# A recommender tower on one core: ten tables picked by one-hot instead of seven, ScalarE places rows, packed features

### Which function is being tuned?

```python
e = jnp.stack([tbl_0[ids[:, 0]], tbl_1[ids[:, 1]], ..., tbl_25[ids[:, 25]]], axis=1)  # [2048, 26, 128]
combined = jnp.concatenate([dense[:, None, :], e], axis=1)                            # [2048, 27, 128]
interactions = jnp.einsum('bfd,bgd->bfg', combined, combined)
z = jnp.concatenate([dense, interactions[:, iu, ju]], axis=1)      # iu, ju: upper triangle, 351 pairs
h = jnp.concatenate([z, dense], axis=1)
h = jnp.maximum(h @ W_top1 + b_top1, 0.0)                           # W_top1 [607, 512]
h = jnp.maximum(h @ W_top2 + b_top2, 0.0)                           # W_top2 [512, 256]
return h @ W_top3                                                   # [256, 1]
```

### What does the change do?

The kernel is written anew on the same plan. Ten tables are picked instead of seven, so 16 are fetched instead of 19. In the first pair only six are picked and the other four are fetched once per tile by indirect DMA (`early`); the special treatment of the last pair is gone. Tables come from the host padded to 1024 rows on 128 partitions (before: 125), in three staging slots that the MLP weights take over once all tables are split. ScalarE, not VectorE, copies all transposed rows to `feat`, which is packed to 27 features per sample (before: padded to 32). Picks alternate between two PSUM banks, pairs have a bank of their own, dot products are kept in two copies per tile instead of four. The ids for the one-hots are loaded two tables at a time into one buffer. The order of work on every engine is new, and the last pair's first layer is no longer done in halves.

```diff
-SELECTED = [0, 7, 8, 10, 14, 17, 18]
+SELECTED = [0, 7, 8, 10, 14, 17, 18, 19, 22, 23]
-STAGES = 4
+STAGES = 3
+NE = 4
+N0 = NS - NE
+EARLY = SELECTED[N0:]
-GROUP_SIZES = [4, 4, 4, 4, 2, 1]
+GROUP = 4
+GROUPS = [(S0 + g, S0 + g + GROUP) for g in range(0, NF, GROUP)]
-GRAMS = 4
+GRAMS = 2
+def pick_no(i, o):
+    return o if i == 0 else N0 + (i - 1) * NS + o
...
-        feat = sb("feat", [P, 2, P, SUB], F32)
+        feat = sb("feat", [P, 2, P, F], F32)
-        pick_bank = psum("pick_ps", [P, 512])
+        pick_ps = psum("pick_ps", [P, 2, 512])
+        pairs_ps = psum("pairs_ps", [P, 512])
... (sync)
+            def load_table(o):
+                if o >= STAGES:
+                    sp.wait_ge(low_done, o - STAGES + 1)
+                sp.dma_start(tables_s[o % STAGES], padded[o]).then_inc(table_in[o], 16)
...
+            for o in range(4, NS):
                 load_table(o)
+                if o >= N0 - 1 and o - N0 + 1 < NS // IDS:
+                    k = o - N0 + 1
+                    if k * IDS < N0:
+                        sp.wait_ge(onehot_done, pick_no(0, k * IDS + IDS))
+                    load_ids_b(1, k)
+            sp.wait_ge(low_done, NS)
+            sp.dma_start(weights[0:ZK, 0:ZC * H1].rearrange("k (c n) -> k c n", c=ZC),
+                         w1_pairs.rearrange("(c k) n -> k c n", c=ZC)).then_inc(w1z_in, 16)
+            sp.wait_ge(high_done, NS)
+            for k in range(2):
+                sp.dma_start(w1ab[k], w1_dense[k]).then_inc(w1ab_in, 16)
... (tensor)
+            for o in range(N0):
+                if o < NG + 1:
+                    turn_rows(0, o - 1)
                 pick(0, o)
+            gram_blocks(0, 0)
+            gram_blocks(0, 1)
... (pick(1, 0) to pick(1, 9) between turn_rows(1, *), gram_blocks(1, *), turn_rows(2, *))
+            pe.wait_ge(w1z_in, 16)
+            pe.wait_ge(w1d_done, 1)
+            pe.wait_ge(mlp_in, 64)
+            for i in range(1, NP - 1):
+                t = 2 * i
+                gram_blocks(t, 0)
+                turn_rows(t + 1, 0)
+                gram_blocks(t, 1)
+                turn_pairs(t - 1)
+                pick(i + 1, 0)
+                turn_rows(t + 1, 1)
                 layer1_in_turn(i - 1, 0)
+                pick(i + 1, 1)
                 layer1_in_turn(i - 1, 1)
+                turn_rows(t + 1, 2)
+                pick(i + 1, 2)
                 layer1_in_turn(i - 1, 2)
+                pick(i + 1, 3)
+                turn_rows(t + 1, 3)
                 layer1_in_turn(i - 1, 3)
+                pick(i + 1, 4)
... (the second tile in the same way, with pick(i + 1, 5) to (i + 1, 9) and layer2)
... (vector)
-            def place_rows(i, u, g, first=False):
+            def split_table(o):
+                table = tables_s[o % STAGES]
                 dve.wait_ge(table_in[o], 16)
+                if o > 0:
+                    dve.wait_ge(high_done, o)
+                    dve.wait_ge(low_done, o)
+                dve.tensor_scalar(leading.bitcast(U32), table.bitcast(U32), LEADING, None, ALU.bitwise_and)\
                     .then_inc(leading_done, 1)
                 dve.wait_ge(leading_done, o + 1)
+                dve.tensor_tensor(parts[:, o, 1, :], table, leading, ALU.subtract).then_inc(low_done, 1)
... (scalar)
+            def place_rows(t, g):
+                a, b = (S0 - NE, S0) if g < 0 else GROUPS[g]
+                k = turn_no(t, g)
+                act.wait_ge(turned, k + 1)
+                act.activation(feat[:, t % 2, :, a:b],
+                               turn_ps[:, k % BANKS, :].rearrange("d (s p) -> d p s", p=P), ACT.Copy)\
+                    .then_inc(turn_taken, 1)
```

More of the change, by code:

```diff
@@ L43, with turn_no @@
 QUADS = P // SUB
-ROWS = 1000
 CHUNKS = 8
-CR = ROWS // CHUNKS
 PARTS = 2
 LEADING = 0xFFFFF000
-STAGES = 4
+STAGES = 3
 RING = 3
 NS = len(SELECTED)
-NL = len(LATE)
-NE = NS - NL
 NF = len(FETCHED)
 S0 = 1 + NS
-GROUP_SIZES = [4, 4, 4, 4, 2, 1]
-GROUPS = [(S0 + sum(GROUP_SIZES[:g]), S0 + sum(GROUP_SIZES[:g + 1])) for g in range(len(GROUP_SIZES))]
+NE = 4
[3 more added lines that the diff above has]
+GROUPS = [(S0 + g, S0 + g + GROUP) for g in range(0, NF, GROUP)]
 NG = len(GROUPS)
-assert GROUPS[-1][1] == F
-GRAMS = 4
+assert GROUPS[-1][1] == F and NE == GROUP
+IDS = 2
+BANKS = 2
+GRAMS = 2
 GB = SUB // GRAMS
[L65 to L88, removed]
+def turn_no(t, g):
+    return t * NG + g + min(t + 1, 2)
+def pick_no(i, o):
+    return o if i == 0 else N0 + (i - 1) * NS + o
 def pair_rows():
@@ L128, in tower @@
         ident = sb("ident", [P, P], F32)
[L129 to L134, removed]
+        row_i = sb("row_i", [P, CHUNKS], I32)
+        row_id = sb("row_id", [P, CHUNKS], F32)
+        weights = sb("weights", [P, STAGES * ROW], F32)
+        w1z = weights[0:ZK, 0:ZC * H1].rearrange("k (c n) -> k c n", c=ZC)
+        w1d = weights[:, ZC * H1:(ZC + 1) * H1]
+        w2s = weights[:, (ZC + 1) * H1:(ZC + 1) * H1 + C1 * H2].rearrange("k (c n) -> k c n", c=C1)
+        tables_s = [weights[:, k * ROW:(k + 1) * ROW] for k in range(STAGES)]
         b1s = sb("b1s", [P, C1], F32)
@@ L160, in tower @@
[L160 to L164, removed]
[L165 to L167 removed]
+        y = sb("y", [P, NT], F32)
+        yt = sb("yt", [NT, P], F32)
+        turn_ps = psum("turn_ps", [P, BANKS, 512])
+        gram_ps = psum("gram_ps", [P, GRAMS, 512])
@@ L174, in tower @@
+        ids_b_in = [sem(f"ids_b_in{k}") for k in range(NS // IDS)]
         staged_in = sem("staged_in")
@@ L252, in _ @@
[L252 to L269, removed]
@@ L292, in _ @@
-            load_w2(1)
-            after_rows(1, 0, 3)
             sp.dma_start(w3s[:, :], w3.to_broadcast([P, H2])).then_inc(mlp_in, 16)
             sp.dma_start(b2s[:, :], b2.to_broadcast([P, H2])).then_inc(mlp_in, 16)
[L296 to L302, removed]
+            for i in range(NP):
+                if i + 1 < NP:
+                    sp.wait_ge(staged_taken, 2 * i + 2)
+                    load_dense(i + 1)
+                if i == 0:
+                    sp.wait_ge(turned, turn_no(1, -1) + 1)
+                else:
+                    sp.wait_ge(hidden, i * C1)
+                load_zt(i)
+                if i + 2 < NP:
+                    for k in range(NS // IDS):
+                        sp.wait_ge(onehot_done, pick_no(i + 1, k * IDS + IDS))
+                        load_ids_b(i + 2, k)
@@ L320, in fetch @@
                     .then_inc(landed, 16)
[L322 to L328, removed]
+            for t in range(NT):
+                u = t % 2
+                if t < 2:
+                    pool.wait_ge(ids_in[t], 16)
+                    for n in range(NE):
+                        fetch(early_rows[:, u, n, :], t, NF + n, EARLY[n], early_in[u])
@@ L338, in _ @@
[L338 to L342, removed]
         @block.tensor
         def _(pe):
[L346 to L351, removed]
-                for s in range(a, b):
-                    t = pe.transpose(turn_ps[:, bank, (s - a) * P:(s - a + 1) * P],
-                                     rows[:, u, s - S0, :], ident[:, :])
-                t.then_inc(turned, 1)
@@ L357, in gram_blocks, with turn_rows @@
-            def gram_blocks(i, u, c, last=False):
-                if c == 0:
-                    pe.wait_ge(turn_taken, group_turn(i, u, NG - 1) + (BANKS + 1))
-                    pe.wait_ge(staged_taken, i * 2 + (u + 1))
-                    if last:
-                        pe.wait_ge(late_taken, u + 1)
-                pe.wait_ge(gram_taken, i * (2 * GRAMS) + (u * GRAMS + c + 1))
-                for k in range(GB):
+            def turn_rows(t, g):
+                u, k = t % 2, turn_no(t, g)
+                if g < 0:
+                    pe.wait_ge(early_in[u], 16 * NE)
+                else:
+                    pe.wait_ge(rows_in[u][g], 16 * GROUP * (t // 2 + 1))
+                if k >= BANKS:
+                    pe.wait_ge(turn_taken, k - BANKS + 1)
+                for n in range(GROUP):
+                    source = early_rows[:, u, n, :] if g < 0 else rows[:, u, g * GROUP + n, :]
+                    m = pe.transpose(turn_ps[:, k % BANKS, n * P:(n + 1) * P], source, ident[:, :])
+                m.then_inc(turned, 1)
@@ L371, in gram_blocks, with turn_pairs @@
                 m.then_inc(grammed, 1)
-            def turn_pairs(i, u, last=False):
-                pe.wait_ge(pairs_done, i * 2 + (u + 1))
-                pe.wait_ge(turn_taken, pairs_turn(i, u, last) + 1)
-                flat = pairs[:, u, :, :].rearrange("p k f -> p (k f)")
+            def turn_pairs(t):
+                pe.wait_ge(pairs_done, t + 1)
+                if t > 0:
+                    pe.wait_ge(zt_done, t)
+                flat = pairs[:, t % 2, :, :].rearrange("p k f -> p (k f)")
@@ L387, in pick @@
+                if i <= 1:
+                    pe.wait_ge(high_done, o + 1)
+                    pe.wait_ge(low_done, o + 1)
+                pe.wait_ge(onehot_done, k + 1)
+                if k >= 2:
```

(264 more changed lines are left out.)

509 lines of the change are left out of this document (130 added, 379 removed).

### Where does the old version spend its time?

The page is one execution under the profiler, slowest core; times in us unless marked ns, Lnnn a source line. Parts: engine busy times, 40 slices in busy tenths (PEclk is TensorE's granted clock), DMA queues, the critical chain, the costliest instruction groups (busy, mean ns, idle before and its releaser), DMA issues.

```text
span 415.2 us, 13014 instructions
## 1 busy us (share of the span) xinstructions
PE 314.9 (76%) x5733; PEld 277.6 (67%) x5733; DVE 256.7 (62%) x657; ACT 99.3 (24%) x184; POOL 295.8 (71%) x315
## 2 busy tenths in 40 slices
PE   0146568897999894989949896889939697777776
PEld 0046567786898784868838775778838586656576
DVE  3058757985976793578735794478736586344242
ACT  1013315115122411152101411042201521402021
POOL 6777777777777777777777777777777777777500
PEclk9999867998999998799969999699978999969899
DMA  5654455762254226322462216422472222222200
GB/s 114 113 172 156 152 132 142 191 117 80 58 105 102 66 58 122 83 59 66 85 124 53 67 52 113 97 53 65 83 118 61 68 57 67 53 58 53 58 3 1
DMA packets 22140, 36.10 MB, mean 87 GB/s; under 512 B 5714, under 2 KB 15674, under 8 KB 22084
## 3 DMA queue, kind: packets, MB, share of 16 engines
q0 software_dynamic: 9856, 20.20, 24.2%
q1 hardware_dynamic: 12228, 15.06, 12.0%
HBM read 35.24 MB, written 0.01 MB: 85 GB/s over the span
## 4 chain that ended last, share of the span: by engine, by line
POOL 30%; PE 25%; DMA 16%; issue 13%; DVE 11%; SPq 3%; ACT 0%; POOLq 0%; DVEq 0%
POOL rows L318 29%; DMA feat<-tbl 9%; DVE onehot L601 8%; DMA rows<-tbl,idx 7%; PE pick_ps L389 7%; PE gram_ps L369 6%; PE turn_ps L353 4%; PE mlp_ps L402 3%; PE mlp_ps L421 2%; SPq L237 2%; DVE feat L626 2%; PE pick_ps L421 1%; POOL late_rows L318 1%; PE mlp_ps L404 1%; PE turn_ps L379 1%
## 5 line engine op out<-in xcount | busy, mean ns | idle before, releaser
L318 POOL DMA_INDIRECT rows<-tbl,idx x304 | 291.2, 958 | 93.6 <-issue 88.7
L389 PE MATMUL pick_ps<-onehot,parts 125*128 125x256 f32 x864 | 126.5, 303 | 27.1 <-DVE onehot L601 13.6
L601 DVE TENSOR_SCALAR onehot<-ids_b,row_id 125x256 fp32r<-125x256 int32 x432 | 132.8, 379 | 10.7 <-DMA ids_b<-ids_selected 10.7
L389 PEld LDWEIGHTS pick_ps<-onehot,parts 125*128 125x128 f32 x864 | 115.7, 206 | 32.2 <-issue 26.7
L626 DVE COPY feat<-turn_ps 128x512 f32<-128x512 f32 (+1 forms) x90 | 52.1, 590 | 113.5 <-PE turn_ps L353 113.5
L353 PE MATMUL turn_ps<-ident,rows 128*128 128x128 f32 x304 | 54.7, 300 | 51.8 <-DMA rows<-tbl,idx 46.4
L353 PEld LDWEIGHTS turn_ps<-ident,rows 128*128 128x128 f32 x304 | 38.3, 151 | 59.0 <-DMA rows<-tbl,idx 38.4
L369 PEld LDWEIGHTS gram_ps<-feat 128*32 128x32 f32 x4096 | 48.5, 116 | 31.5 <-issue 25.4
L369 PE MATMUL gram_ps<-feat 128*32 128x27 f32 x4096 | 57.0, 201 | 15.8 <-issue 10.5
L770 ACT ACTIVATE gram<-gram_ps 128x216 f32<-128x216 f32 x64 | 22.3, 350 | 107.6 <-PE gram_ps L369 106.2
L793 ACT ACTIVATE staged<-pick_ps 128x256 f32<-128x256 f32 x54 | 20.7, 382 | 102.8 <-PE pick_ps L389 102.8
(11 more groups left out here) (38 smaller groups left out, 114.9 us busy)
## 6 DMA issues: line engine op xcount, KB each, us to landing
ids_b<-ids_selected SPq DMA_DIRECT2D x8, 875.0 KB
rows<-tbl,idx POOLq DMA_INDIRECT x304, 2.8
feat<-tbl SPq DMA_DIRECT2D x7, 500.0 KB
staged<-dense_t SPq DMA_DIRECT2D x8, 128.0 KB
zt<-dense_t SPq DMA_DIRECT2D x8, 128.0 KB, 2.8
w1z<-w_pairs SPq DMA_DIRECT2D x3, 234.0 KB
w1ab<-w_dense SPq DMA_DIRECT2D x2, 256.0 KB
w2s<-w SPq DMA_DIRECT2D x2, 256.0 KB
```

The costliest lines, as they stand in the source:

```text
L318: pool.indirect_dma_start(to, None, tables[table], bass.IndirectOffsetOnAxis(ap=idx[:, t, n:n + 1], axis=0))\
L389: m = pe.matmul(pick_ps, parts[:, o, q, c * D:(c + 1) * D], onehot[:, o % RING, c, :], start=(c == 0 and q == 0), stop=(c == CHUNKS - 1 an ...
L601: t = dve.tensor_scalar(onehot[:, o % RING, c, :], ids_b[:, i % 2, o, :], row_id[:, c:c + 1], None, ALU.is_equal)
```

### What were the times without the change?

| | |
|---|---|
| median of 3 runs | 418.22 us (416.21 to 418.38) |
| the profiled execution's own time | 417.03 us |
| its span in the trace | 415.2 us, mean granted TensorE clock 0.93 |
| PE busy (matmul) | 314.9 us, 76% |
| POOL busy | 295.8 us, 71%, 304 row fetches of 958 ns plus issue gaps |
| DVE busy | 256.7 us, 62% |
| ACT busy | 99.3 us, 24% |
| chain that ended last, by share | POOL row fetches 29%, issue 13%, DMA of the tables 9%, DVE one-hots 8%, DMA of rows 7%, PE picks 7%, PE dot products 6% |
| VectorE, table split | L608 x7 mean 728 ns, L614 x7 mean 1247 ns |
| VectorE copies turned rows to `feat` (L626) | 52.1 us in 90 copies |
| ScalarE copies of picks to `feat` (L787) | 30.6 us in 16 copies, 1928 ns each (128x1024) |

### What was predicted before the run?

The prediction took steady pairs to be bound by TensorE's work, 43.3 us each: start 105, six pairs 260, last stage 38, sum 403, plus 2 outside the span, 405 us. Range 388 to 421 us in 8 of 10 cases.

### Did it help?

New time over old: 1.2182, so slower.

The changed kernel took 509.14 us (median of 4 runs, 504.0 to 511.23) against 417.37 us before (416.21 to 418.38): ratio 1.2182, 95% interval 1.2075 to 1.2288. I had forecast 405 us.

What follows compares the result with a forecast made beforehand.

Steps and rivals of the forecast that it cites:

- That fewer row fetches would take GpSimd off the path: Steady pairs: GpSimd, setting the pace with 38 fetches in 47.4 us, would have 32 fetches, 40 us.
- That a steady pair would become 43.3 us of TensorE work: Steady pair: 37.4 us of matmuls, plus 6.9 for three more picks, less 1.0 for six fewer transposes.
- That a pair would therefore take 43.3 us: Steady pairs: bound by TensorE's work, barely above GpSimd's 40 us, so six pairs take 260 us.
- The start: Up to pair 1: six tables save some 4 us, but one-hots, late splits and weights delay; 105 us, 9 later.
- the prediction's strongest rival: Interleaved order stalls TensorE, a pair takes 46 us; late weights hold pair 1 until 112; 428 us. Slower overall: chance 0.17.
- The last stage: Last pair, without picks: 21.2 us plus a second MLP of 11.8, with waits some 38 us.
- the 4 of the forecast: Gain per steady pair: from 47.4 us, paced by GpSimd, to 43.3 us, bound by TensorE.

### Why was the prediction wrong?

The direction and the size were both wrong: 405 us forecast, 509.1 measured. The step that failed took a steady pair's time to be TensorE's work, 43.3 us, and put the waits between that work at nothing. A pair took 59.3 us. The size of the work was nearly right, and the conclusion was not.

**That fewer row fetches would take GpSimd off the path: right.** It led the chain of waits with 30% and now has 1%; it waits for TensorE instead.

**That a steady pair would become 43.3 us of TensorE work: nearly right as work.** In the changed kernel one pair (173.3 to 232.6 us, 758 matmuls) held 45.6 us of busy TensorE at a mean granted clock of 0.88. With the dot products spread and two broadcasts of ids per pair issued earlier, a pair at full clock held 41.9 us. The difference goes with the lower clock: over the whole run the same 6009 matmuls kept TensorE busy for 364.3 us in the first and 344.9 us in the second.

**That a pair would therefore take 43.3 us: wrong, and this is nearly the whole miss.** Six pairs took 355.5 us between the first dot products of pair 1 and of the last pair (111.4 to 466.9), against 260 forecast. TensorE stood still inside blocks of dot products, where the program has no wait: 8.1 to 9.6 us once in each of five pairs, 3.7 us once in the first of them, and 1.2 to 2.3 us at ten other places inside the blocks or right behind them. In the gap looked at closely, no 16 KB instruction transfer began for 11 us, while broadcast ids kept the DMA engines 59% busy. The next one landed at 212.1 us, and TensorE went on at 213.5. Every gap of this kind ends 1.2 to 1.6 us after such a landing.

**The main cause of the slowdown** is TensorE running out of instructions. The new order puts two things together: 256 weight loads and 256 small matmuls within 4 us, and right ahead of them three broadcasts of 256 KB, which copy the ids for the one-hots to all 128 partitions. Undoing both by order alone, with the same computation and the same bytes, took the kernel from 509.1 to 436.1 us, which is 73 of the 92 us lost. Parts of it, and few ids in place of the order:

- ids to one partition instead of 128, order unchanged (later picks then use old ids): 461.8 us, and the long gap in a block fell to 1.0 to 1.6 us;
- two of five broadcasts per pair issued earlier, nothing else: 468.9 us, and that gap fell to 1.3 to 2.5 us;
- dot products cut in halves with slow matmuls between, broadcasts as they were: 473.7 us, long gaps of 3.5 to 8.3 us left;
- few ids and spread dot products: 436.3 us, none of these gaps over 1 us left.

The traces time it. In the changed kernel the instruction transfer that ended a long gap began 8.0 to 9.5 us after TensorE had begun the 256 instructions before the gap; with few ids it was 0.9 to 1.6 us at the same places. TensorE went on 2.3 to 2.7 us later in both, and 256 instructions there last 2.0 to 2.5 us, so with few ids only a short gap remains.

The gap costs a little more than its length. The granted clock fell from 1.00 (2.4 GHz) to 0.50 (1.2 GHz) while TensorE stood still, and the next pick took 3.76 us instead of some 2.2. The 19 us of longer busy time named above go with such stretches.

The kernel before has the same amount of dot products and loads 875 KB of ids per pair, yet its dot products lost only 10.5 us to "issue" in the whole run. It issues blocks half as large, most of them with a pick, transposes or a first-layer group between, and it loads the ids of a pair in one transfer. There an instruction block landed at 160 us while such a transfer ran from 155 to 169 us. So not every broadcast holds the blocks up, and which property of the new ones does it (three transfers in place of one, or where they stand) wasn't tried.

The Trainium skill, page "Runtime: NRT & Kernel Launch", section "Instruction fetch mechanics", says that an engine's instructions stream in 16 KiB blocks of 256 over a DMA queue of its own, at a cost that is "mostly hidden". The trace agrees on the blocks (47 transfers of 16 KB for 12,018 instructions) and differs on the rest: here the supply was exposed by up to 9.6 us at a time. The Trainium skill, page "DMA: Bandwidth & Descriptors", section "Queues, rings and completion order", says that a DMA engine takes turns between its queues packet by packet. By that alone a block would not wait for the whole broadcast. In the five long gaps it arrived only when the ids had nearly drained. Fetched rows came late with it: queue q0 moved 16 packets from 204.7 to 210 us and 88 from 211 to 212. Why is open.

**The start** was forecast at 105 us and pair 1's dot products began at 111.4. TensorE stood for 6.7 us in the first pair's dot products and went on at 60.0 us, 1.2 us after an instruction block had landed. VectorE stood for 13.5 us between two table splits. The profile calls that "issue", but the program waits there for a copy by ScalarE that stands behind its copies of those dot products: it ended at 66.74 us and VectorE went on at 66.83. With three of the broadcasts ahead cut to one partition, the gaps were still 4.7 and 11.4 us and the start was no earlier; two tables of 512 KB and two other broadcasts still stood on that queue, and which of them delays the block wasn't tried. The MLP weights were late as well, as the prediction's strongest rival had it: VectorE waited 9.7 us for them, until 94.95 us. That rival put pair 1 at 112 us.

**The last stage** was forecast at 38 us from its first dot product and took 42.5, with three gaps of 2.0 to 2.2 us in and around its dot products.

**What is left when the long gaps are gone.** With the dot products spread and two broadcasts per pair issued earlier, the 436.1 us are still 4.5% more than before. A pair then takes 46.3 us, 41.9 of it work; most of the rest are waits for one-hots and for ScalarE's copies of picks. The old pair, bound by GpSimd, took 47.4. So three more picked tables buy about 1 us a pair, not the 4 of the forecast. The prediction's strongest rival had such waits, with 46 us a pair and 428 us in all; the forecast had left them out. The first copy of picks for pair 1 comes 14 us later than before (107.6 against 93.7). Then six pairs take 277.6 us against 266.7: the old kernel had fetched rows ahead, so that its first pair took only 40 us, and its sixth, in which two picks fewer are made, took 37.2. The last pair, where the old kernel waited for the end of the fetches, is 8 us shorter (47.1 against 54.8). In sum 17 us.

### What carries over to other kernels?

When work moves onto an engine, its busy time is a floor and not a forecast. Look in the groups for idle time labelled "issue" ahead of the shortest instructions. If it falls where the program has no wait, and an instruction transfer lands just before it ends, their supply is at its limit. If the program waits there, look for the semaphore first. Keep long runs of tiny matmuls apart with slow ones, and don't put large broadcasts right in front of them; here the order alone was worth 73 us. And the step from one engine's limit of 47 us to another's work of 42 has to be charged the waits of the new chain, here some 4 us, before it counts as a gain.

### What did the runs show that I had not expected?

- TensorE can stand for 8 to 10 us with no semaphore involved, while transfers of data by another queue keep the DMA engines 59% busy.
- Both sides add to the gap: with few ids it was 1.0 to 1.6 us, with blocks half as large 3.5 to 8.3 us, and with both it was gone.
- "issue" is not always instruction supply. A gap of 1.4 to 1.5 us opens each of the pairs 2 to 7 in the version with spread dot products and earlier ids, though no instruction block has landed for 12 us or more. In pair 3 ScalarE's two copies of picks run from 200.86 us, 5.29 us for both, so the first ends at about 203.5, and TensorE goes on at 203.60:

```profile
203.60 0.76 PE L307 MATMUL gram_ps<-feat 128*27 128x27 f32 x64 [1.46 <-issue]
```
```profile
200.86 5.29 ACT L621 ACTIVATE feat<-staged 128x1408 f32<-128x1408 f32 x2
```

The program waits for that copy there. A gap inside a block, where no wait stands in the program, is the one that a semaphore can't explain.
